# Score tiles for the row maxima: in pairs, at the end of a unit, with one maximum of two tiles

### What does this kernel compute?

```python
mods = (silu(c) @ ada_w + ada_b)[:, None, :]
m0, m1, m2, m3, m4, m5 = split(mods, 6, axis=-1)
y = layer_norm(x) * (1 + m1) + m0
q, k, v = heads(y @ qkv_w + qkv_b)
scores = einsum('bhqd,bhkd->bhqk', q, k) / sqrt(36)
x = x + m2 * (merge(softmax(scores) @ v) @ out_w + out_b)
y = layer_norm(x) * (1 + m4) + m3
x = x + m5 * (gelu(y @ w1 + b1) @ w2 + b2)
```

### What was edited?

Tiles come in pairs, an even one and the next, into both banks of `scs`. One `tensor_reduce` on VectorE takes both and writes two columns of `rowneg`. Both semaphores count pairs. TensorE makes a unit's first pair behind all other jobs of the unit, ahead of `product`; a second pair of a unit comes behind the next unit's `sct` products, as before. The job "M" moves behind the pair. VectorE takes the unit's maxima at the end of its part of the unit. The tables of tiles in the first batch and in the prologue hold even counts.

```diff
--- before.py
+++ after.py
@@ -170,7 +170,7 @@
         for tile in range(N_SCORE):
             unit = 8 * q - 10 + tile // 2
             if kind == "first" and q == 1:
-                unit = (0, 0, 0, 1, 1, 1, 2, 2, 2, 3, 3, 3, 4, 4, 5, 5)[tile]
+                unit = (0, 0, 0, 0, 1, 1, 2, 2, 3, 3, 3, 3, 4, 4, 5, 5)[tile]
             if 0 <= unit < UN:
                 tiles[unit].append((q, tile))
     return tiles
@@ -178,7 +178,7 @@
 
 N_SCORE = HQ * NT
 TILES = {kind: score_tiles(kind) for kind in JOBS}
-SCORES_WITH_V = (0, 3, 6, 9, 12)
+SCORES_WITH_V = (0, 2, 6, 8, 12)
 N_PARTS = 3
 PART = E // N_PARTS
 K_ORDER = (4, 0, 1, 2, 3)
@@ -1186,16 +1186,16 @@
                               mm[uses.bank(job)][:, 0:HALF].rearrange("p (h d) -> p h d", d=HD),
                               f32(v_sb[:, t, heads, 0:HD]), ALU.subtract).then_inc(v_done, 1)
 
-        def max_of(n, q, tile):
-
-            dve.wait_ge(scs_full, n + 1)
+        def max_of_pair(n, q, tile):
+
+            dve.wait_ge(scs_full, n // 2 + 1)
             i, t = divmod(tile, NT)
-            dve.tensor_reduce(rowneg[:, q * HQ + i, t:t + 1], scs[:, tile % 2, :], AX_X, ALU.max,
+            dve.tensor_reduce(rowneg[:, q * HQ + i, t:t + 2], scs[:, :, :], AX_X, ALU.max,
                               negate=True).then_inc(scs_free, 1)
 
         def split_maxima(count, q):
 
-            dve.wait_ge(scs_free, count * N_SCORE)
+            dve.wait_ge(scs_free, count * N_SCORE // 2)
             if not (isinstance(count, int) and count == 1):
                 dve.wait_ge(neg_done, count - 1)
             heads = slice(q * HQ, (q + 1) * HQ)
@@ -1286,10 +1286,10 @@
         chunk_low(0, 0, 4, pro)
         for i, (half, t) in enumerate(V_FIRST):
             v_low(0, ("V", 0, half, t), pro)
-            for n in range(SCORES_WITH_V[i - 1] if i else 0, SCORES_WITH_V[i]):
-                max_of(n, 0, n)
-        for n in range(SCORES_WITH_V[-1], N_SCORE):
-            max_of(n, 0, n)
+            for n in range(SCORES_WITH_V[i - 1] if i else 0, SCORES_WITH_V[i], 2):
+                max_of_pair(n, 0, n)
+        for n in range(SCORES_WITH_V[-1], N_SCORE, 2):
+            max_of_pair(n, 0, n)
         split_maxima(1, 0)
         for t in range(NT):
             normalise(1, xt, rstd_done, xhat_done, t)
@@ -1356,9 +1356,9 @@
                 tiles = TILES[kind][unit]
 
                 def maximum(some):
-                    for q, tile in some:
-                        max_of((b * NQ + q) * N_SCORE + tile, q % NQ, tile)
-                        if tile == N_SCORE - 1:
+                    for q, tile in some[::2]:
+                        max_of_pair((b * NQ + q) * N_SCORE + tile, q % NQ, tile)
+                        if tile == N_SCORE - 2:
                             split_maxima(b * NQ + q + 1, q % NQ)
 
                 for job in JOBS[kind].get(unit - 1, ()):
@@ -1380,7 +1380,6 @@
                     norm(b - 1, H - 2 + unit // 2)
                 if unit % 2 == 0 and unit >= 4:
                     norm(b, unit // 2 - 2)
-                maximum(tiles[:1])
                 if kind == "mid":
                     for t in LN_LATE.get(unit, ()):
                         normalise(b + 1, xt, rstd_done, xhat_done, t)
@@ -1397,7 +1396,7 @@
                         moments_b(0, t)
                     for t in {28: (0, 1), 29: (2, 3)}.get(unit, ()):
                         normalise_b(0, t)
-                maximum(tiles[1:])
+                maximum(tiles)
             if kind != "last":
                 return
             def scale_head(h):
@@ -1597,11 +1596,13 @@
 
         def scores(n, q, tile):
 
-            if not (isinstance(n, int) and n < 2):
-                pe.wait_ge(scs_free, n - 1)
+            if tile % 2 == 0 and n >= 2:
+                pe.wait_ge(scs_free, n // 2)
             i, t = divmod(tile, NT)
-            pe.matmul(scs[:, tile % 2, :], qs[q % 2][0:3 * HD, i, t * P:(t + 1) * P],
-                      ks[q % 2][0:3 * HD, i, :], start=True, stop=True).then_inc(scs_full, 1)
+            last = pe.matmul(scs[:, tile % 2, :], qs[q % 2][0:3 * HD, i, t * P:(t + 1) * P],
+                             ks[q % 2][0:3 * HD, i, :], start=True, stop=True)
+            if tile % 2:
+                last.then_inc(scs_full, 1)
 
         def maxima(job, count, uses):
 
@@ -1752,11 +1753,8 @@
                     merge_head(b - 1, H - 2 + unit // 2)
                 if unit % 2 == 0 and unit >= 4:
                     merge_head(b, unit // 2 - 2)
-                some_scores(tiles[:1])
                 for job in JOBS[kind][unit]:
-                    if job[0] == "M":
-                        maxima(job, b * NQ + job[1] + 1, uses)
-                    elif job[0] == "P":
+                    if job[0] == "P":
                         project(b + job[1], job[1], job[2], uses, 1 if job in EARLY[kind] else None)
                     elif job[0] == "V":
                         project_v(job, uses)
@@ -1777,7 +1775,10 @@
                 for job in JOBS[kind].get(unit + 1, ()):
                     if job in EARLY[kind]:
                         project(b + job[1], job[1], job[2], uses, 0)
-                some_scores(tiles[1:2])
+                some_scores(tiles[:2])
+                for job in JOBS[kind][unit]:
+                    if job[0] == "M":
+                        maxima(job, b * NQ + job[1] + 1, uses)
                 if unit >= 1:
                     product(b, unit - 1)
                 elif kind != "first":
```

### What does the profiler show before the change?

One profiled execution on the slowest core, in us unless ns is written; L12 is line 12 of the kernel. 1 busy time (PEld: TensorE's weight loads), 2 busy tenths in 40 slices (PEclk: granted clock), 3 DMA queues, 4 the chain that ended last, 5 costly groups with the idle time before them and its releaser, 6 DMA issues. The chain is left out here.

```text
span 2132.5 us, 29293 instructions
## 1 busy us (share of the span) xinstructions
PE 2057.8 (96%) x11592; PEld 1710.3 (80%) x11592; DVE 1173.2 (55%) x1958; ACT 1023.0 (48%) x1335; POOL 310.8 (15%) x331
## 2 busy tenths in 40 slices
PE   7899999999999999999987999999999999999998
PEld 4656787787877878778766898989899888888887
DVE  4677888888888888887895432222212213222212
ACT  4365766767667676676775423232322213131321
POOL 2121121121211212112133010101010000101010
PEclk9999999999999999999998999999999999999999
DMA  8453343333443334423453302020110202020100
GB/s 263 142 169 116 102 138 130 110 117 109 134 135 110 116 111 133 136 87 116 146 153 100 124 1 78 1 78 1 44 36 1 78 1 78 1 78 1 56 1 23
DMA packets 108392, 189.53 MB, mean 89 GB/s; under 512 B 23928, under 2 KB 24952, under 8 KB 108256
## 3 DMA queue, kind: packets, MB, share of 16 engines
q1 hardware_dynamic: 103760, 174.17, 26.0%
q0 software_dynamic: 3232, 12.30, 2.0%
q10 hardware_dynamic: 1264, 1.20, 0.2%
HBM read 130.39 MB, written 56.70 MB: 88 GB/s over the span
## 5 line engine op out<-in xcount | busy, mean ns | idle before, releaser
L1450 DVE TENSOR_TENSOR h_lo<-g_f,h_hi 128x512 fp32r<-128x512 f32 x144 | 105.1, 730 | 678.6 <-ACT h_hi L1133 678.6
L1193 DVE TENSOR_REDUCE rowneg<-scs 128x1 f32<-128x512 f32 x512 | 345.2, 684 | 157.9 <-PE scs L1603 157.1
L1130 ACT ACTIVATE g_f<-mm,b_sb 128x512 f32<-128x512 f32 x144 | 99.0, 688 | 663.0 <-PE mm L1529 663.0
L1349 DVE TENSOR_TENSOR e_lo<-e_f,e_hi 128x1024 fp32r<-128x1024 f32 x256 | 335.7, 1311 | 5.9 <-ACT e_hi L1072 5.9
L1064 ACT ACTIVATE e_f<-sct 128x1024 f32<-128x1024 f32 x256 | 261.0, 1020 | 116.7 <-PE sct L1745 116.2
L1529 PE MATMUL mm<-z_hi,w_hi 128*128 128x512 f32 x720 | 285.2, 396 | 2.5 <-DVE z_lo L1343 2.0
L1529 PE MATMUL mm<-z_lo,w_hi 128*128 128x512 f32 x720 | 284.2, 395 | 0.0
L1860 PE MATMUL pv<-w_piece,h_hi 128*128 128x256 f32 x1024 | 278.7, 282 | 2.5 <-DVE h_lo L1450 2.5
L1072 ACT ACTIVATE e_hi<-e_f 128x1024 fp32r<-128x1024 f32 x256 | 271.0, 1059 | 7.1
L1603 PE MATMUL scs<-ks,qs 108*128 108x512 f32 x512 | 221.9, 439 | 9.5 <-DVE rowneg L1193 8.5
L1529 PE MATMUL mm<-z_hi,w_lo 128*128 128x512 f32 x576 | 227.6, 395 | 0.0
(11 more groups left out here) (195 smaller groups left out, 4001.7 us busy)
## 6 DMA issues: line engine op xcount, KB each, us to landing
qk_scr<-dense SPq DMA_DIRECT2D x72, 512.0 KB, 3.0
qs<-qk_scr SPq DMA_DIRECT2D x192, 144.0 KB
ks<-qk_scr SPq DMA_DIRECT2D x192, 144.0 KB
xt<-in_x SPq DMA_DIRECT2D x32, 288.0 KB, 4.0
xn<-x SPq DMA_DIRECT2D x32, 288.0 KB, 7.3
xr<-x SPq DMA_DIRECT2D x32, 288.0 KB, 3.9
out_x<-xr SPq DMA_DIRECT2D x32, 288.0 KB, 2.1
res<-in_x SPq DMA_DIRECT2D x28, 288.0 KB, 6.0
```

The source lines that it names most:

```text
L1130: act.activation(g_f[:, j % 2, :], mm[(j + 1) % 2][:, :], ACT.Gelu_apprx_tanh, bias=b1_sb[:, j:j + 1]).then_inc(s["g_done"], 1)
L1193: dve.tensor_reduce(rowneg[:, q * HQ + i, t:t + 1], scs[:, tile % 2, :], AX_X, ALU.max, negate=True).then_inc(scs_free, 1)
L1349: dve.tensor_tensor(e_lo[:, parity, :], e_f[:, parity, :], f32(e_hi[:, parity, :]), ALU.subtract).then_inc(elo_done, 1)
L1450: dve.tensor_tensor(h_lo[:, j % 2, :], g_f[:, j % 2, :], f32(h_hi[:, j % 2, :]), ALU.subtract).then_inc(s["h_done"], 1)
```

### How long did it take before?

| | |
|---|---|
| time, median of 3 | 2129.06 us (2128.81 to 2130.53) |
| profiled execution: its time, its span | 2134.67 us, 2132.5 us |
| TensorE busy with matmuls | 2057.8 us, 96% |
| VectorE busy | 1173.2 us, 55% |
| ScalarE busy | 1023.0 us, 48% |
| window 500 to 700 us: TensorE, VectorE, ScalarE busy | 195.81, 171.07, 142.28 us |
| window 50 to 300 us: TensorE, VectorE, ScalarE busy | 238.97, 185.59, 146.78 us |

### Faster or slower?

Slower: a run takes 1.7% more time than it did.

The changed kernel takes 2167.63 us (median of 4 runs, 2165.51 to 2170.02) where the kernel before, run beside it, takes 2129.18 us. The ratio is 1.0172, with a 95% interval of 1.0160 to 1.0185: 38.5 us more, and outside the range that was predicted.

What follows compares the result with a forecast made beforehand. The prediction took TensorE to bound the kernel where the change acts. From 2129 us it took 12 off for waits, added 2 for e_lo and 5 for second pairs: 2124, a little back in the first batch, 2123 us; range 2110 to 2134.

Steps and rivals of the forecast that it cites:

- TensorE bounds the stage, and a shorter maximum is worth nothing by itself: Attention half: VectorE waits for TensorE, maxima idle 157 us behind score products, so only the time TensorE stands still counts.
- The wait for a score bank goes, 8.5 us: TensorE, 50 to 1130 us: a whole unit between one pair's maximum and the next pair's products removes this 8.5 us.
- Second pairs wait for the first one's maximum, 5 us: Units or prologue with four tiles: both banks are taken, so about 1 us each in some five places, 5 us added.
- The wait ahead of the transposition of the maxima goes, 5.3 us: TensorE, 50 to 1130 us: the transposition comes behind the unit's other products, so most of 5.3 us should go.
- Most units have about that slack: VectorE's subtraction for e_lo starts about 0.6 us later; most units absorb it, light ones get 2 us more waiting.
- The strongest way to the other side: Later maximum pushes e_lo's subtraction past the product by 0.1 us in most of 256 units: 25 us more, about 2140 us.

### Why was the prediction wrong?

The prediction was 2123 us, 6 us faster, and the kernel took 2167.63 us, 38 us slower.

**The main cause.** TensorE waits for a bank of the jobs' accumulators (`mm`), since VectorE reads that bank only behind the maximum: such waits rose from 6.0 to 16.4 us in the profile, and the eight units of a batch that hang on this place of the maximum (4, 8, 9, 13 to 16 and 22) lost 23 us in the six middle batches. With both score tiles behind a unit's jobs, all of the maximum falls at the unit's end: it ended 0.51 us into the next unit, where the last of two single maxima had ended at its start. VectorE takes its work in a fixed order, and first behind the maximum (and the splitting of the maxima, where a group ends) stands the subtraction that frees the bank for the next job. At the same time the score tile that TensorE used to make between `sct` and the job is gone from there, so TensorE comes sooner to a bank that is free later; at one such place the job started 1.35 us after `sct` and, with the bank freed in time, 0.69 us after it: 0.66 us lost. With the pairs put in front of the jobs, and nothing else undone, the ratio to the kernel before was 1.0000 (0.9991 to 1.0009), against 1.0172; with the subtractions taken ahead of the maximum, six of those eight units were back at their old length to within 0.04 us and two were 0.18 and 0.52 us shorter, though that kernel, at 1.0121, lost elsewhere by waiting for score banks. The order alone, tile by tile and with single maxima, cost 0.99% by itself. The maximum of two tiles at once, which must wait for its second tile and ends 0.17 us later, and the units of the first batch with two pairs go with the rest; that split is read from the lengths of the units, as no run has pairs in the new order with the old table of the first batch.

**"TensorE bounds the stage, and a shorter maximum is worth nothing by itself."** Right. The maxima took 33 us less of VectorE's time and the kernel was slower; with the same wide maximum in front of the jobs the time was that of the kernel before.

**The wait for a score bank goes, 8.5 us.** Wrong in sign: it rose to 13.0 us. The term took all of it for waits of units that would get a whole unit of room. But 4.6 of the 8.5 us stood in the prologue, where the tiles are made close together; there the waits became 6.0 us. Another 3.5 us stood in unit 31 of six batches, 0.58 us each, and became 0.90 us each: unit 31 follows a short unit, and its pair needs both banks, so it waits for the end of the maximum of the whole pair before.

**Second pairs wait for the first one's maximum, 5 us.** The time came out close, but in part by luck: the prologue and the two units of the first batch that follow one with two pairs lost 1.1 + 1.5 + 1.7 = 4.3 us. At the first of these units the wait has the cause that was named:

```profile
85.98 0.63 PE L1746 MATMUL sct<-qs,ks 110*128 110x512 f32 x2
86.19 1.23 DVE L1193 TENSOR_REDUCE rowneg<-scs 128x2 f32<-128x1024 f32 x1 [3.10 <-PE scs L1602]
87.47 0.73 PE L1602 MATMUL scs<-ks,qs 108*128 108x512 f32 x2 [0.85 <-DVE rowneg L1193]
```

At the second, the recorded wait is for a bank of `mm` behind two maxima of pairs (`v_sb`, 1.51 us, where it was 0.70), which is the main cause again. And the prologue's 1.1 us is no larger than what the prologue differs by between executions.

**The wait ahead of the transposition of the maxima goes, 5.3 us.** Mostly right: 1.4 us were left. The 5.3 us all stood in unit 6 of the six middle batches, and that unit became 0.49 us shorter. But the wait had been for a bank of `mm`, and the jobs of other units took over waits of the same kind.

**"Most units have about that slack", 2 us for a later e_lo.** The lateness of about 0.6 us was well sized: at one place the last maximum of a unit ended 0.03 us before the next `sct` and, after the change, 0.51 us behind it. But the 2 us were too small even for `e_lo`: TensorE's waits for it grew by 5.9 us, from 25.1 to 31.0, and one light unit (30) of each batch but the last lost 0.53 us that way, some 4 of the 38 us. And this was the step that failed: the lateness was followed to one reader only. Ahead of the subtraction for `e_lo` stands the one that frees the bank of `mm`, and it had no such slack: `e_lo` is wanted at the end of the unit, the bank at its beginning. The sum had no term for it, and it cost most of the 38 us.

**The strongest way to the other side** was given as `e_lo` pushed past its product by 0.1 us in most of 256 units, 25 us on top and about 2140 us; added to the sum of 2123 us, that makes 2148. The loss came by the same lateness, but mainly through the subtraction ahead of that one, in a few units instead of most, and it was larger. With the maximum moved behind the subtraction for `e_lo`, the waits for `e_lo` fell to 11.3 us, but those for the score banks rose to 97.5 us, and the kernel took 1.0455 times the time of before.

**The Trainium skill** bears on it in two places. "PSUM — Partial Sum Buffer", Engine vs sequencer instructions, says that VectorE's queue is strictly first in, first out: the trace agrees, as ScalarE had finished its own reading of the bank at 604.77 us, and VectorE's subtraction began only at 606.22, behind the maximum and the two short operations that split the maxima. "Perfetto Trace Analysis", Optimizing Tensor Performance, advises that independent groups of products rotate through PSUM banks, so that one is read out while the next is computed; here the two `mm` banks do so, and 39 waits of jobs' first products with 15.0 us, where the kernel before had one with 0.7 us, show that the rotation only works while the reader comes in time.

### What carries over to other kernels?

When work on an engine off the path moves later, list everything that stands behind it in that engine's order and ask for each when it is wanted; the tightest reader need not be the one with the longest wait in the profile. Here it was one that showed almost no wait before: 0.7 us ahead of the jobs' first products, against 25.1 us for `e_lo`. A tile of independent work between two dependent steps of the busy engine is also slack for the others, and to move it away takes that slack. Work whose result nobody needs soon is best put where the helping engine would otherwise be idle, here under a unit's long job, and not at the seam where the next unit's buffers must be freed.

### What did the runs show that was not expected?

- Unit lengths repeat so well that a loss of 1.7% could be put to single units: in six middle batches, 19 of 32 units kept their length to within 0.05 us, and half of the loss sat in four.
- The idle time that the profile gives for TensorE understates a stall: at one place it showed 0.45 us where the job started 0.66 us late, and units 4, 8 and 16 lost 0.24 to 0.31 us with no such wait recorded. So 15.0 us of waits stand for more than 15 us of time.
- Holding both score banks for one maximum leaves little room for lateness: over the whole execution TensorE waited 13.0 us for the maximum in the changed kernel, 38.0 us with the maximum behind the subtraction for the bank, and 97.5 us with it behind `e_lo` too. With single tiles in the same new order it was 6.6 us.
- The kernel with pairs ahead of the jobs has the waits for the score banks (15.1 us against 8.5) and the losses of the first batch with two pairs (1.5 us more than before, over the batch), and still takes the time of the kernel before: units 9 and 30 became 0.28 us shorter each, and the last batch 3.6 us shorter. The parity is a balance of small gains and losses beside the loss that is gone.
